# Second mixture of experts: empty experts left out of the later twelve, and a bulk row load moved behind a weight load

## Chip, cores and metric

The kernel runs on one core of one Trainium2 chip. The metric is the device time of one execution in microseconds (us). The runs shown of the kernel before are 920.4, 919.99 and 923.69 us, median 920.4.

## What is computed

A graph network of 625 nodes with 256 features, in two layers. Each layer adds a graph attention part, a mixer part and, last, a mixture of experts. Only the mixtures matter here. The first has 8 experts with a hidden width of 1024, the second 16 experts with a hidden width of 512; each token goes to the two experts with the highest gate values. Cut from the reference (second mixture):

```python
gate_logits = x @ gate_w + gate_b
topk_vals, topk_idx = jax.lax.top_k(gate_logits, K)          # K = 2 of E = 16
topk_w = jax.nn.softmax(topk_vals, axis=-1)
h = jax.nn.relu(jnp.einsum('bsh,ehf->bsef', x, w1) + b1)
expert_out = jnp.einsum('bsef,efh->bseh', h, w2) + b2
sel = jnp.take_along_axis(expert_out, topk_idx[:, :, :, None], axis=2)
moe = jnp.sum(topk_w[..., None] * sel, axis=2)
y = x + moe                                                   # then a layer norm, the output
```

The reference on its fixed inputs gives the second mixture's experts 0 to 15 these numbers of tokens: 1, 0, 24, 68, 15, 0, 225, 46, 176, 4, 7, 0, 0, 342, 342, 0 (1250 in all).

## The kernel before

Each mixture (`moe` on every engine, m = 0 and 1) runs in these steps.

- **Routing.** TensorE makes the gate values (line 1566), VectorE takes the top two (lines 1050 to 1053), TensorE sums up ranks (lines 1571 and 1573), and VectorE works out, for each expert, its tokens (line 1084), its number of chunks of 128 rows (lines 1086 to 1091; an expert without tokens has one chunk as well), the first slot of each expert by a doubling scan (lines 1093 to 1100), and each token's two slots (lines 1101 to 1108).
- **Rows to slots.** POOL scatters the rows to the DRAM tensor `expert_in` with ten indirect DMAs (line 498). The first chunks (two in the first mixture, three in the second: `DIRECT`) are not read back: VectorE writes one-hot matrices (lines 1117 and 1123) and TensorE makes the rows by products (lines 1585 and 1592).
- **Loads.** SP waits for all ten scatters (line 367) and issues three loads of rows (line 369): the next chunk, the chunks up to the sixth (`HEAD`), and the rest, which is 19 chunks (2432 KB) in the second mixture.
- **Expert loop.** For e = 0, 1, ... each engine reads the expert's number of chunks from `chunk_i` into a register and loops over them. TensorE (lines 1605 to 1639) waits for the expert's weights, does the up products (by the helper at line 1319), turns the next chunk (line 1601) and does the down products (line 1638). ScalarE copies the next chunk's rows (line 697) and does its half of the ReLU with the bias `moe_b1` (line 721). VectorE does the other half (line 1152), copies the turned chunk (line 1138) and keeps the result (line 1160). SP (lines 373 to 388) waits for each result, stores it to `expert_out` (line 380) and, after the last chunk of an expert, issues the next weights.
- **Weights.** The second mixture's weights lie in four places, expert e in place e % 4 (`load_expert`, lines 352 to 356: two DMAs of 512 KB). Experts 0 to 3 are loaded well before the mixture; expert e + 4 is loaded once expert e's results are stored.
- **End.** SP waits for all stores (line 389); POOL gathers the slots with ten indirect DMAs (line 506); VectorE adds them up (lines 1164 to 1171), and the last layer norm and the output follow.

All loads and stores of SP leave by one DMA queue in the order in which they are issued. Nothing but the semaphores sets the order between engines.

```python
                for c0, c1, name in row_groups(m):
                    sp.dma_start(x_all[m][:, c0 * D:c1 * D].rearrange("p (c d) -> p c d", d=D),
                                 xs[c0 * P:c1 * P].rearrange("(c p) d -> p c d", p=P)).then_inc(S[name], 16)
```

Of the kernel before, what the change touches and what calls it, by code (L numbers as in the profile page):

```python
# [23 lines left out]
NT = 5  # L24
# [31 lines left out]
DIRECT = (2, 3)  # L56

# [27 lines left out]
def build(nc, t):  # L85
    ctx = ExitStack()
    with ctx:
        def sb(name, shape, dt=F32):
            return ctx.enter_context(nc.sbuf_tensor(name, shape, dt))
# [87 lines left out]
        chunk_ends = sb("chunk_ends", [P, NT - 1])  # L177
        exceeds = sb("exceeds", [P, E1, NT - 1])
        chunk_n = sb("chunk_n", [P, E1])
        scan_a = sb("scan_a", [P, E1])  # L180
        scan_b = sb("scan_b", [P, E1])
# [99 lines left out]
        def expert_down(h, u):  # L281
# [19 lines left out]
                 "hT_filled hT_kept qk_min qk_exp qk_ready qk_filled num_filled num_kept chosen_ready ranks_filled slots_ready "  # L301
# [8 lines left out]
        def _(sp):  # L310
# [52 lines left out]
            def moe(m, experts):  # L363
# [9 lines left out]
                for e in range(experts):  # L373
                    n = sp.value_load(chunk_i[0:1, e:e + 1], min_val=1, max_val=NT)
# [8 lines left out]
                    if m == 0 and e + 2 < E0:  # L383
                        load_ff(DEPTH + e + 2, t["moe0_w1"][e + 2], t["moe0_w2"][e + 2])
                    elif m == 0 and e + 2 == E0:
                        load_ff(DEPTH + E0, t["mix1_w1"], t["mix1_w2"])
                    elif m == 1 and e + 4 < E1:
                        load_expert(e + 4)
# [5 lines left out]
            load_expert(1)  # L394
            load_expert(3)
            sp.wait_ge(S["down_filled"], BANKS * (DEPTH + 1))
            load_expert(0)
            load_expert(2)
# [9 lines left out]
        def _(pool):  # L408
# [24 lines left out]
            pool.iota(chunk_ends[:], pattern=[[P, NT - 1]], base=P, channel_multiplier=0, allow_small_or_imprecise_dtypes=True)  # L433
# [1400 lines left out]
```

## Time and profile before

| | |
|---|---|
| median of the runs | 920.4 us |
| the profiled execution | 918.48 us, its span 916.8 us |
| mean granted TensorE clock | 0.965 of full speed |
| TensorE (PE) busy | 782.3 us, 85% |
| VectorE (DVE) busy | 482.3 us, 53% |
| ScalarE (ACT) busy | 296.0 us, 32% |
| POOL busy | 133.8 us, 15% |
| DMA, mean | 83 GB/s |
| second mixture: routing begins, last store issued | 770, 891 us |

Times in the rows are from the start of the span. PEld is TensorE's weight load, which lies beside its matmuls. A name with a q (PEldq, DVEq, SPq) is that engine's sequencer: register work, loads of registers, branches and the issue of DMAs, none of which is counted as busy. In the chain that ended last each piece is what the next one waited for; "issue" is time in which the engine waited for nothing that the profile shows.

### The profile page before, as it was taken

The page shows a single profiled execution, that of the slowest core. Times are in us where ns is not written, and L with a number is a line of the kernel's source. Part 1 is how long each engine was busy: PE and PEld are TensorE (multiplying, and loading weights), DVE is VectorE, ACT ScalarE, POOL GpSimd, SP SyncE. Part 2 cuts the span into 40 slices and gives each one's busy share as a digit, 9 for nine tenths or more (in the row PEclk, how much of TensorE's full clock was granted, in tenths as well). Part 3 has the DMA queues.
Part 4 walks back from the last instruction along what each step waited for, and adds up shares of the span by engine and source line. Part 5 has one row for each costly group of instructions (what it writes and reads, how often), then busy time and mean ns, then how long its engine had stood idle before and what let it go on. Part 6 is the DMA issues. An engine that isn't in the chain of part 4 may idle for free.

```text
span 916.8 us, 13713 instructions
## 1 busy us (share of the span) xinstructions
PE 782.3 (85%) x4221; PEld 575.5 (63%) x4221; DVE 482.3 (53%) x1290; ACT 296.0 (32%) x609; POOL 133.8 (15%) x119
## 2 busy tenths in 40 slices
PE   5777788998999899989989899496899798869990
PEld 3333346786678667855768799366575354668880
DVE  4888873336444534450252222368659996623335
ACT  1466544413341334213012222001149580113320
POOL 4000001010101010104040000410008400510004
PEclk9999999999999999999999999899999799989995
DMA  9900001000300030021215543420002000196612
GB/s 347 368 11 0 0 5 42 1 0 1 138 1 1 0 139 1 1 73 65 92 58 196 201 187 124 135 96 0 1 1 93 0 1 1 53 336 221 218 36 85
DMA packets 31157, 76.24 MB, mean 83 GB/s; under 512 B 2937, under 2 KB 21506, under 8 KB 27138
## 3 DMA queue, kind: packets, MB, share of 16 engines
q1 hardware_dynamic: 29186, 70.34, 21.3%
q0 software_dynamic: 1920, 5.25, 1.8%
q8 instruction: 29, 0.48, 0.2%
q14 instruction: 22, 0.18, 0.1%
HBM read 60.52 MB, written 15.06 MB: 82 GB/s over the span
## 4 chain that ended last, share of the span: by engine, by line
PE 62%; DVE 18%; POOL 5%; issue 5%; DMA 4%; ACT 4%; DVEq 2%; SPq 1%; ACTq 0%; POOLq 0%
PE mps L1319 33%; PE gps L1638 8%; PE gps L1319 6%; PE mps L1730 3%; PE mps L1331 3%; PE gps L1397 3%; POOL expert_in L498 2%; PE gps L1361 2%; DVE arena L931 2%; DMA ff_w<-in_moe_w 2%; DVE arena L1190 2%; PE mps L1343 1%; DVE graph L888 1%; DVE arena L935 1%; POOL graph L506 1%
## 5 line engine op out<-in xcount | busy, mean ns | idle before, releaser
L1319 PE MATMUL mps<-q_T,ff_w 128*128 128x128 f32 x800 | 97.9, 280 | 10.2 <-issue 10.1
L1319 PEld LDWEIGHTS mps<-q_T,ff_w 128*128 128x128 f32 x800 | 95.4, 195 | 16.1 <-issue 14.9
L1638 PE MATMUL gps<-ff_w,att_T 128*128 128x256 f32 x400 | 92.7, 381 | 0.1
L931 DVE TENSOR_TENSOR arena<-arena 128x640 f32<-128x640 f32 x55 | 52.2, 961 | 72.9 <-ACT arena L619 62.3
L1319 PE MATMUL mps<-normed_T,ff_w 128*128 128x512 f32 (+1 forms) x288 | 82.3, 441 | 3.4 <-DVE normed_T L818 2.7
L1319 PE MATMUL mps<-ff_w,arena 128*128 128x256 f32 x360 | 79.0, 381 | 4.3 <-ACT arena L554 4.3
L1638 PEld LDWEIGHTS gps<-ff_w,att_T 128*128 128x128 f32 x400 | 73.5, 191 | 8.8 <-ACT att_T L721 0.3
L1319 PEld LDWEIGHTS mps<-ff_w,arena 128*128 128x128 f32 x360 | 68.1, 190 | 14.2 <-ACT arena L554 5.3
L1397 PE MATMUL gps<-graph 128*128 128x512 bf16 x352 | 64.1, 308 | 13.9 <-DVE graph L888 7.6
L419 POOL TENSOR_SCALAR var_eps<-mv 128x5 f32<-128x5 f32 x14 | 3.8, 268 | 462.5 <-DVE mv L803 458.5
L1152 DVE TENSOR_SCALAR att_T<-mps,moe_b 128x128 f32<-128x128 f32 x100 | 32.5, 348 | 73.5 <-PE mps L1319 73.4
L1319 PEld LDWEIGHTS mps<-normed_T,ff_w 128*128 128x128 f32 x288 | 44.9, 193 | 39.4 <-issue 34.9
L721 ACT ACTIVATE att_T<-mps,moe_b 128x128 f32<-128x128 f32 x100 | 33.3, 365 | 110.4 <-PE mps L1319 110.4
L1331 PE MATMUL mps<-zero_b 128*128 128x512 bf16 x206 | 51.2, 401 | 11.5 <-DMA arena<-expert_out,slot_i 11.5
L888 DVE TENSOR_SCALAR graph<-iota,edge_f 128x640 bf16<-128x640 f16 x176 | 59.7, 381 | 1.3 <-PE gps L1397 1.3
L1397 PEld LDWEIGHTS gps<-graph 128*128 128x128 bf16 x352 | 23.3, 99 | 54.0 <-DVE graph L888 47.2
L1730 PE MATMUL mps<-arena,gat_w 128*33 128x512 f32 (+1 forms) x160 | 48.1, 458 | 6.3 <-DVE arena L935 6.3
L1160 DVE COPY arena<-gps 128x256 f32 x36 | 15.3, 424 | 71.2 <-PE gps L1638 71.2
L1319 PE MATMUL mps<-mix_w,normed_T 128*128 128x256 f32 x200 | 44.7, 382 | 3.4 <-DVE normed_T L818 2.8
L935 DVE SCALAR_TENSOR_TENSOR arena<-arena,graph 128x640 f32<-128x640 f32 x55 | 46.5, 862 | 0.0
L1331 PEld LDWEIGHTS mps<-zero_b 128*128 128x128 bf16 x206 | 20.7, 103 | 36.5 <-DMA arena<-expert_out,slot_i 12.0
L1319 PEld LDWEIGHTS mps<-mix_w,normed_T 128*128 128x128 f32 x200 | 37.6, 190 | 9.4 <-DVE normed_T L818 3.8
(315 smaller groups left out, 1197.9 us busy)
## 6 DMA issues: line engine op xcount, KB each, us to landing
ff_w<-in_moe_w SPq DMA_DIRECT2D x16, 1024.0 KB, 6.9
ff_w<-in_moe_w SPq DMA_DIRECT2D x32, 512.0 KB, 5.2
ff_w<-in_ff_w SPq DMA_DIRECT2D x8, 1024.0 KB, 10.9
expert_out<-arena SPq DMA_DIRECT2D x36, 128.0 KB, 1.7
mix_w<-in_mix_w SPq DMA_DIRECT2D x4, 1024.0 KB, 4.9
expert_in<-arena SPq DMA_DIRECT2D x1, 3456.0 KB, 25.3
expert_out<-arena SPq DMA_DIRECT2D x1, 3456.0 KB, 30.3
graph<-expert_in SPq DMA_DIRECT2D x1, 2432.0 KB, 10.3
```

The lines of the kernel that those rows point to most:

```text
L498: pool.indirect_dma_start(xs, bass.IndirectOffsetOnAxis(ap=slot_i[:, s, i:i + 1], axis=0), normed[:, i, :], None).then_inc(S["scattered"], 16)
L721: ins = act.activation(hid_chunk[:, j, :], mps[:, 1024 * h + q * P:1024 * h + (q + 1) * P], ACT.Relu, bias=moe_b1[:, m, e * 4 * Q + j:e * ...
L888: dve.tensor_scalar(hot_src[:, s, :], iota[0:EP, :], edge_f[:, 0, c], None, ALU.is_equal)\
L931: dve.tensor_tensor(p1[:, i, :], p1[:, i, :], p2(i), ALU.max).then_inc(S["prob2_taken"], 1)
L935: dve.scalar_tensor_tensor(out=p1[:, i, :], in0=p1[:, i, :], scalar=1.0, in1=count_src[:, i, :], op0=ALU.min, op1=ALU.mult).then_inc(S["pr ...
L1152: ins = dve.tensor_scalar(hid_chunk[:, j, :], mps[:, c:c + P], moe_b1[:, m, e * 4 * Q + j:e * 4 * Q + j + 1], 0.0, ALU.add, ALU.max)
L1190: ins = dve.tensor_tensor_reduce(prob[:, i, :], gps[:, 0:NP], no_edge[:, i, :], 1.0, NOEDGE * 2, ALU.add, ALU.max, hmax[:, i, h:h + 1])
L1319: ins = pe.matmul(out[:, c:c + w], lhsT, rhs[:, c:c + w], start=(n == 0), stop=(n == len(pairs) - 1))
L1331: pe.matmul(mps[:, b * 512:(b + 1) * 512], zero_b[:, 0:P], zero_b[:], start=True, stop=True)
L1397: ins = pe.matmul(gps[:, c:c + w], hot_dst[:, s, :], hot_src[:, s, c:c + w], start=False, stop=False, skip_group_check=True)
L1638: ins = pe.matmul(gps[:, 512:512 + D], hid_chunk[:, j, :], wd[:, j, :], start=(j == 0), stop=(j == J - 1))
L1730: ins = pe.matmul(mps[0:DH + 1, c:c + n], xh[:, s, h, :], head_prob[h % 2][:, s, c:c + n], start=(s == 0), stop=(s == NT - 1))
```

## The change

The chunk count of the second mixture's experts 4 to 15 may now be 0. Its first four experts run as before, with at least one chunk each. VectorE then works out a ranked order: `rank_i` row 0 holds chunk counts, row 1 expert numbers, of the experts that have chunks, in ascending order; the unused places say expert 0 with one chunk. Positions 4 and up run four at a time: `quads` rounds (1, or 2 where more than 12 experts have chunks), then a last four. Expert number, weight address in DRAM and bias column come from registers. The third load of rows is issued by SP behind the weight load that follows expert 0's store, in both mixtures.

```diff
@@ build @@
-        chunk_ends = sb("chunk_ends", [P, NT - 1])
-        exceeds = sb("exceeds", [P, E1, NT - 1])
+        chunk_from = sb("chunk_from", [P, E1, NT])
+        exceeds = sb("exceeds", [P, E1, NT])
...
-        scan_a = sb("scan_a", [P, E1])
-        scan_b = sb("scan_b", [P, E1])
+        scan_a = sb("scan_a", [P, 2, E1])
+        scan_b = sb("scan_b", [P, 2, E1])
@@ sync @@
-            def load_expert(e):
-                half = slice(e % 4 // 2 * KD * H1, (e % 4 // 2 + 1) * KD * H1)
-                sp.dma_start(ff_w1[:, e % 2, half], t["moe1_w1"][e]).then_inc(S["expert_loaded%d" % (e % 4)], 16)
-                sp.dma_start(ff_w2[:, e % 2, half], t["moe1_w2"][e]).then_inc(S["expert_loaded%d" % (e % 4)], 16)
+            def load_expert(u, e):
+                half = slice(u // 2 * KD * H1, (u // 2 + 1) * KD * H1)
+                sp.dma_start(ff_w1[:, u % 2, half], t["moe1_w1"][bass.ds(e, 1)][0]).then_inc(S["expert_loaded%d" % u], 16)
+                sp.dma_start(ff_w2[:, u % 2, half], t["moe1_w2"][bass.ds(e, 1)][0]).then_inc(S["expert_loaded%d" % u], 16)
+            def load_ranked(u, p):
+                load_expert(u, sp.value_load(rank_i[0:1, 1, bass.ds(p, 1)], min_val=0, max_val=E1 - 1))
...
-                for c0, c1, name in row_groups(m):
+                for group in row_groups(m)[:2]:
+                    load_rows(*group)
...
+                if m == 0:
+                    for e in range(E0):
+                        store_chunks(chunk_i[0:1, e:e + 1])
+                        if e + 2 < E0:
+                            load_ff(DEPTH + e + 2, t["moe0_w1"][e + 2], t["moe0_w2"][e + 2])
...
+                        if e == 0:
+                            load_rows(*row_groups(m)[2])
+                else:
+                    sp.wait_ge(S["order_ready"], 1)
+                    for u in range(RING):
+                        store_chunks(chunk_i[0:1, u:u + 1])
+                        load_ranked(u, RING + u)
+                        if u == 0:
+                            load_rows(*row_groups(m)[2])
+                    quads = sp.value_load(quads_i[0:1, 0:1], min_val=1, max_val=E1 // RING - 2)
+                    with sp.Fori(0, quads) as q:
+                        for u in range(RING):
+                            store_chunks(rank_i[0:1, 0, bass.ds(q * RING + (RING + u), 1)])
+                            load_ranked(u, q * RING + (2 * RING + u))
+                    for u in range(RING):
+                        store_chunks(rank_i[0:1, 0, bass.ds(quads * RING + (RING + u), 1)])
@@ gpsimd @@
-            pool.iota(chunk_ends[:], pattern=[[P, NT - 1]], base=P, channel_multiplier=0, allow_small_or_imprecise_dtypes=True)
+            link(pool.iota(chunk_from[:], pattern=[[0, E1], [P, NT]], base=0, channel_multiplier=0, allow_small_or_imprecise_dtypes=True))
+            link(pool.memset(chunk_from[:, 0:RING, 0:1], -1.0))
@@ scalar, and in the same way vector @@
+                for e in range(E0 if m == 0 else RING):
+                    run_expert(chunk_i[0:1, e:e + 1], e)
+                if m == 1:
+                    act.wait_ge(S["order_ready"], 1)
+                    quads = act.value_load(quads_i[0:1, 0:1], min_val=1, max_val=E1 // RING - 2)
+                    with act.Fori(0, quads) as k:
+                        for u in range(RING):
+                            run_expert(rank_i[0:1, 0, bass.ds(k * RING + (RING + u), 1)], ranked(k * RING + (RING + u)))
+                    for u in range(RING):
+                        run_expert(rank_i[0:1, 0, bass.ds(quads * RING + (RING + u), 1)], ranked(quads * RING + (RING + u)))
...
-                                                     bias=moe_b1[:, m, e * 4 * Q + j:e * 4 * Q + j + 1])
+                                                     bias=moe_b1[:, m, bass.ds(e * (4 * Q) + j, 1)])
@@ vector, routing @@
+                counted = exceeds[:, 0:experts, 1 - m:NT]
...
-                dve.tensor_scalar(chunk_i[:, 0:experts], chunk_n[:, 0:experts], 1.0, None, ALU.add)
+                dve.tensor_scalar(chunk_i[:, 0:experts], chunk_n[:, 0:experts], 1.0 - m, None, ALU.add)
+                if m == 1:
+                    dve.tensor_copy(scan_a[:, 1, 1:experts], exceeds[:, 0:experts - 1, 0])
...
@@ vector, behind the one-hot matrices @@
+                if m == 1:
+                    square = [P, E1, E1]
+                    rank, filled = a[:, 1, :], exceeds[:, :, 0]
+                    same = flat(x_mix[:])[:, 0:E1 * E1].rearrange("p (k e) -> p k e", e=E1)
+                    taken = flat(x_mix[:])[:, E1 * E1:3 * E1 * E1].rearrange("p (v k e) -> p v k e", k=E1, e=E1)
+                    dve.tensor_copy(rank_values[:, 0, :], chunk_n[:])
+                    dve.tensor_tensor(rank_values[:, 1, :], iota_f[:], filled, ALU.mult)
+                    dve.tensor_tensor(quads_f[:], rank[:, E1 - 1:E1], filled[:, E1 - 1:E1], ALU.add)
+                    link(dve.tensor_tensor(same, rank[:, None, :].broadcast_to(square), iota_f[:, :, None].broadcast_to(square), ALU.is_equal))
+                    for v in range(2):
+                        ins = dve.tensor_tensor(taken[:, v], same, rank_values[:, v, None, :].broadcast_to(square), ALU.mult)
+                    link(ins)
+                    dve.tensor_scalar(quads_i[:], quads_f[:], float(3 * RING), 1.0, ALU.is_gt, ALU.add)
+                    link(dve.tensor_reduce(rank_f[:], taken, AX.X, ALU.add))
+                    dve.tensor_scalar(rank_i[:, 0, :], rank_f[:, 0, :], 1.0, None, ALU.max)
+                    dve.tensor_copy(rank_i[:, 1, :], rank_f[:, 1, :]).then_inc(S["order_ready"], 1)
@@ tensor @@
+                    for u in range(RING):
+                        pe.wait_ge(S["expert_loaded%d" % u], 32)
+                        run_expert(u, chunk_i[0:1, u:u + 1])
+                    pe.wait_ge(S["order_ready"], 1)
+                    quads = pe.value_load(quads_i[0:1, 0:1], min_val=1, max_val=E1 // RING - 2)
+                    with pe.Fori(0, quads) as q:
+                        pe.reg_add(loads_no, loads_no, 32)
+                        for u in range(RING):
+                            pe.wait_ge(S["expert_loaded%d" % u], pe.snap(loads_no))
+                            run_expert(u, rank_i[0:1, 0, bass.ds(q * RING + (RING + u), 1)])
+                    pe.reg_add(loads_no, loads_no, 32)
+                    for u in range(RING):
+                        pe.wait_ge(S["expert_loaded%d" % u], pe.snap(loads_no))
+                        run_expert(u, rank_i[0:1, 0, bass.ds(quads * RING + (RING + u), 1)])
```

## Rows read from the trace of the kernel before

**Rows 1.** Busy time by stretch: us; PE, PEld, DVE, ACT, POOL; granted clock; DMA share; GB/s
```profile
810.00:820.00 10.00, 3.64 (x20) 3.12 (x18) 1.13 (x4) 0.78 (x2) 0.00 (x0) 0.79 1.06 393
820.00:830.00 10.00, 10.00 (x63) 9.26 (x63) 3.36 (x9) 2.67 (x7) 0.00 (x0) 0.86 0.81 295
```
**Rows 2.** Chain that ended last, from the scatters to the last chunk: start, us, what
```profile
803.29 0.33 SPq L369
...
804.14 0.47 SPq L369
...
805.73 2.02 SPq L380
...
809.24 8.08 DMA ff_w<-in_moe_w
817.32 1.27 issue
818.58 3.75 PE mps L1319 x16
...
824.52 1.78 PE mps L1319 x16
...
828.26 1.95 PE mps L1319 x16
...
832.15 1.78 PE mps L1319 x16
...
888.35 1.74 PE gps L1638 x8
```
**Rows 3.** Wait, from 780 us on: us in total, times, longest
```profile
PE mps L1319 <- issue: 6.5, 2, 6.4
```
**Rows 4.** Line 356, second half of an expert's weights, whole mixture: issue to landing
```profile
DMA to landing us min/median/max: 4.5/5.7/10.9
```
**Rows 5.** Line 369, the second mixture's three row loads, us to landing
```profile
DMA to landing us min/median/max: 2.0/3.0/10.3
```
**Rows 6.** Chain that ended last, in the first mixture
```profile
504.98 7.58 DMA ff_w<-in_moe_w
```
**Rows 7.** Reading a chunk count and register work, whole run: ns min/median/max
```profile
L1144 DVEq TENSOR_LOAD <-chunk_i x24: 300/304/315, 470.9 to 886.5; - x24
L1144 DVEq FUSED_REGOPS  x24: 205/205/224, 471.3 to 886.9; - x24
...
L886 DVEq FUSED_REGOPS  x88: 57/70/81, 24.8 to 126.2; - x88
...
L1614 PEldq COMPARE_BRANCH  x36: 67/78/231, 477.2 to 888.8; - x36
```
**Rows 8.** Instructions in order of time around one change of expert
```profile
886.11 2.02 PE L1319 MATMUL mps<-q_T,ff_w 128*128 128x128 f32 x16
886.34 0.42 DVE L1160 COPY arena<-gps 128x256 f32 x1 [1.38 <-PE gps L1638]
...
887.39 0.35 DVE L1152 TENSOR_SCALAR att_T<-mps,moe_b 128x128 f32<-128x128 f32 x1 [0.63 <-PE mps L1319]
...
888.18 1.89 PE L1638 MATMUL gps<-ff_w,att_T 128*128 128x256 f32 x8
```
**Rows 9.** Start of the run, instructions in order of time
```profile
2.67 0.15 POOL L433 IOTA chunk_ends<- 128x4 f32 x1
...
5.88 1.73 DVE L825 BATCH_NORM_STATS2 stats<-x_res 128x6 f32<-128x256 f32 x5 [5.88 <-POOL v_tok L456]
```
**Rows 10.** Routing and first chunk, instructions in order of time
```profile
785.03 0.24 DVE L1102 TENSOR_TENSOR first_hot<-first_hot,slot 128x80 f32<-128x80 f32 x1
...
791.28 0.87 DVE L1123 SCALAR_TENSOR_TENSOR arena<-iota,slot_f,arena 128x256 f32<-128x256 f16 x2
...
796.04 0.35 DVE L1152 TENSOR_SCALAR att_T<-mps,moe_b 128x128 f32<-128x128 f32 x1 [3.88 <-PE mps L1319]
```
**Rows 11.** Costliest groups of the page: the widest tensor-tensor of VectorE
```profile
L931 DVE TENSOR_TENSOR arena<-arena 128x640 f32<-128x640 f32 x55 | 52.2, 961 | 72.9 <-ACT arena L619 62.3
```

More of the change, by code:

```diff
@@ L56 @@
 DIRECT = (2, 3)
+RING = 4
 COLS = {}
@@ L367, in moe, with load_rows, store_chunks @@
                 sp.wait_ge(S["scattered"], 16 * 2 * NT * (m + 1))
-                for c0, c1, name in row_groups(m):
+                def load_rows(c0, c1, name):
                     sp.dma_start(x_all[m][:, c0 * D:c1 * D].rearrange("p (c d) -> p c d", d=D),
                                  xs[c0 * P:c1 * P].rearrange("(c p) d -> p c d", p=P)).then_inc(S[name], 16)
+                for group in row_groups(m)[:2]:
+                    load_rows(*group)
                 at = sp.alloc_register("sp_slot%d" % m)
                 sp.reg_mov(at, 0)
-                for e in range(experts):
-                    n = sp.value_load(chunk_i[0:1, e:e + 1], min_val=1, max_val=NT)
+                def store_chunks(count):
+                    n = sp.value_load(count, min_val=1, max_val=NT)
                     with sp.Fori(0, n):
@@ L709, in moe, with run_expert @@
                     link(act.activation(x_all[m][:, c * D:(c + 1) * D], rows_bank(c), ACT.Copy))
-                for e in range(experts):
-                    n = act.value_load(chunk_i[0:1, e:e + 1], min_val=1, max_val=NT)
+                def run_expert(count, e):
+                    n = act.value_load(count, min_val=1, max_val=NT)
                     with act.Fori(0, n):
@@ L1142, in moe, with run_expert @@
                 dve.reg_add(turned_no, turned_no, 1)
-                for e in range(experts):
-                    n = dve.value_load(chunk_i[0:1, e:e + 1], min_val=1, max_val=NT)
+                def run_expert(count, e):
+                    n = dve.value_load(count, min_val=1, max_val=NT)
                     with dve.Fori(0, n):
@@ L1161, in moe, with ranked @@
                         dve.reg_add(at, at, D)
+                def ranked(p):
+                    return dve.value_load(rank_i[0:1, 1, bass.ds(p, 1)], min_val=0, max_val=E1 - 1)
+                for e in range(E0 if m == 0 else RING):
+                    run_expert(chunk_i[0:1, e:e + 1], e)
+                if m == 1:
+                    dve.wait_ge(S["order_ready"], 1)
+                    quads = dve.value_load(quads_i[0:1, 0:1], min_val=1, max_val=E1 // RING - 2)
+                    with dve.Fori(0, quads) as k:
+                        for u in range(RING):
+                            run_expert(rank_i[0:1, 0, bass.ds(k * RING + (RING + u), 1)], ranked(k * RING + (RING + u)))
+                    for u in range(RING):
+                        run_expert(rank_i[0:1, 0, bass.ds(quads * RING + (RING + u), 1)], ranked(quads * RING + (RING + u)))
                 dve.wait_ge(S["moe_bias_filled"], m + 1)
@@ L1604, in moe, with run_expert @@
                 pe.reg_add(kept_no, kept_no, 1)
-                for e in range(experts):
-                    if m == 0:
-                        r, u = DEPTH + e, (DEPTH + e) % 2
-                        pe.wait_ge(S["ffw_loaded%d" % u], 32 * (r // 2 + 1))
-                    else:
-                        u = e % 4
-                        pe.wait_ge(S["expert_loaded%d" % u], 32 * (e // 4 + 1))
+                def run_expert(u, count):
                     wu, wd = expert_up(width, u), expert_down(width, u)
-                    n = pe.value_load(chunk_i[0:1, e:e + 1], min_val=1, max_val=NT)
+                    n = pe.value_load(count, min_val=1, max_val=NT)
                     with pe.Fori(0, n):
@@ L1639, in moe @@
                         ins.then_inc(S["y_filled"], 1)
+                if m == 0:
+                    for e in range(E0):
+                        r, u = DEPTH + e, (DEPTH + e) % 2
+                        pe.wait_ge(S["ffw_loaded%d" % u], 32 * (r // 2 + 1))
+                        run_expert(u, chunk_i[0:1, e:e + 1])
+                else:
+                    loads_no = pe.alloc_register("pe_loads")
+                    pe.reg_mov(loads_no, 32)
+                    for u in range(RING):
[5 more added lines that the diff above has]
+                        pe.reg_add(loads_no, loads_no, 32)
+                        for u in range(RING):
+                            pe.wait_ge(S["expert_loaded%d" % u], pe.snap(loads_no))
+                            run_expert(u, rank_i[0:1, 0, bass.ds(q * RING + (RING + u), 1)])
+                    pe.reg_add(loads_no, loads_no, 32)
+                    for u in range(RING):
+                        pe.wait_ge(S["expert_loaded%d" % u], pe.snap(loads_no))
+                        run_expert(u, rank_i[0:1, 0, bass.ds(quads * RING + (RING + u), 1)])
                 for i in range(NT):
```

44 lines of the change are left out of this document (24 added, 20 removed).

## The prediction

> **What bounds it now.** Read first the busy time by stretch, for where TensorE is not full: in the second mixture it is busy 3.64 of 10 us between 810 and 820, at a granted clock of 0.79, then full again [rows 1]. The chain that ended last says why [rows 2]. The ten scatters end at 803.29. SP issues the three row loads, the last at 804.14, then a store of expert 0's result that takes 2.02 us to issue behind them, and then expert 4's weights; the second half, issued at 809.24, lands 8.08 us later at 817.32, and TensorE begins expert 4's chunk at 818.58. It had stood still for 6.4 us [rows 3], so from 812.2. An unhindered second half lands in 4.5 us [rows 4]: the other 3.6 us are the queue behind the 2432 KB of rows, whose landing is the longest of the three loads, 10.3 us [rows 5], against a landing of 2.0 for the first. From 818.58 on TensorE ends every wait: the chain goes chunk after chunk to 890.09 [rows 2].
>
> The chunks after the stall have these prices [rows 2]. The first one, expert 4's, takes 824.52 - 818.58 = 5.94 us: its up products need 3.75 us where others need 1.78 to 2.02, with the lower granted clock of the stretch [rows 1, 2]. The other 17 take 890.09 - 824.52 = 65.57 us, 3.86 each. A chunk that begins an expert costs about 0.15 us more than its neighbour (3.89 against 3.74, starts at 828.26 and 824.52; expert 5's, which also begins one, is the odd cheap one).
>
> **Part 1, the chunks that go.** The token counts of the reference give 22 chunks with the minimum of one, and the trace has 22 of them. Experts 5, 11, 12 and 15 of the later twelve have no token, so 18 chunks are left; expert 1, also empty, stays. The closest that a token comes to choosing one of these is 0.26 in gate value (worked out from the reference), far over what rounding does. With the four forced ones 12 experts have chunks, `quads` is 1 + (12 > 12) = 1, and positions 4 to 11 are filled without a dummy. Four chunks are worth 4 x 3.86 = 15.4 us if TensorE stays the bound. The weight loads fall from 12 to 8, at no gain: they already come in time after the stall.
>
> **Part 2, the moved row load.** Before SP can store expert 0's result it issues two row loads instead of three, and the store should take the usual 0.36 us, not 2.02 with the big load in front. But the weights now need a register read on SP, about 0.6 us. I put the first half's issue at 806.6, the second's at 807.1, where the trace has 809.24 for the second [rows 2]. It lands 4.5 us on [rows 4], at 811.6: just before TensorE wants it, at 812.2. So the 6.4 us stall at expert 4 shrinks to 1 us or less.
>
> It does not vanish, it moves. The rows' data now follow expert 4's. In the trace the rows land at 804.14 + 10.3 = 814.4 and the weights 2.9 us behind them (1.18 MB with a store); the rows themselves hold the queue for some 7.2 us (10.3 less about 3 of fixed time and smaller loads ahead, an estimate) [rows 5]. After the change: 811.6 + 7.2 = 818.8 for the rows, + 2.9 = 821.7 for the next weights (expert 6's), which are issued long before, about 810.5. TensorE is done with expert 4's chunk at 817, stands still for 6 us, and begins expert 6 at 821.7 + 1.27 (landing to start [rows 2]) + 0.1 = 823.1. In either order the queue has to move the rows and two experts' weights by then, and now it has little to do from 804.5 to 807. The next weights, 3 us apart, come in time for a chunk pair of 7.5 us. Bounds for this start: 821.5, if nothing is lost to the order, and 825.5, if SP is held up again in issuing.
>
> The clock will fall as before, since the standstill is as long (6.4 us before): again 5.94 us for the first chunk. Then 12 chunks at 3.86, 46.3 us. Without part 3 the last chunk ends at 823.1 + 5.94 + 46.3 = 875.3, against 890.1: 14.8 us less.
>
> In the first mixture the big load (11 chunks) goes behind expert 2's weights, issued at 490.1. Its rows are needed at about 515, and the stall there ends with weights issued at 504.98 that take 7.58 us [rows 6], when the rows have long landed in either order. Nothing; if the rows were late, up to 1 us.
>
> **Part 3, what an expert's change costs.** Reading a count takes a register load of 304 ns, register work of 205 ns and an assertion [rows 7], with gaps 0.6 us. TensorE's sequencer runs ahead of the array by about that much, which is why only 0.15 us shows. New on TensorE: a computed address and a computed wait, each like the 57 to 70 ns of a computed operand [rows 7], with gaps 0.2 us, all exposed. VectorE gets a second read (0.64 us), two addresses and a bias column (0.1 each with its gap): 0.95 us. At a change of expert VectorE begins its first ReLU 1.28 us after TensorE begins (887.39 against 886.11) and TensorE asks for it at 888.18, 2.07 us after [rows 8]. With the change it ends at 1.28 + 0.95 + 0.35 + 0.05 = 2.63 us, so TensorE waits 0.55 us, its own 0.2 us inside it. ScalarE gets the same reads, but its copied rows are wanted nearly 2 us later, and within an expert the bias column's 0.1 us has 0.5 us of room. Bounds for a change of expert: 0.2 (TensorE's alone) and 1.1 us (all of VectorE's and gaps twice as long). Of the eight ranked experts, expert 4 and 6 read under the stall; six pay 0.5: 3.0 us.
>
> A page prices the read higher. The Trainium skill (DMA: Bandwidth & Descriptors, section Latency and other measured facts) puts a floor of about 600 ns on a `tensor_load`; the trace's 304 ns speak against it here [rows 7]. By the page VectorE would have 0.3 us more at each change, and the sum would come out some 2 us higher.
>
> **Part 4, small costs on the path.** VectorE's routing gets wider scans and one more copy: some 12 instructions wider by up to 16 values, 0.02 us each at most, and 0.1: 0.25 us, and the scatters wait for it. On POOL the table of chunk limits grows from 4 to 80 values with a dependent memset ahead of everything: the iota of 0.15 us stands early in the run, and VectorE's first work waits for POOL until 5.88 [rows 9]: 0.3 us (between 0.1 and 0.5). VectorE's ranking, behind the one-hot matrices, is three products of 256 values, 0.47 us each between the 0.24 of 80 values and the 0.96 of 640 [rows 10, 11], a sum over 512, 0.8, and seven small ones, 1.2: 3.4 us. They lie in its 3.88 us of idle time ahead of the first ReLU (792.15 to 796.04 [rows 10]); were that cover gone, chunk 0 would be late by the excess, still hidden, since SP takes up its result only at 805.7.
>
> **Sum.** -14.8 + 3.0 + 0.25 + 0.3 = -11.2 us, against the profiled execution's 918.48 (1.7 around the span, unchanged): 907.3. The median of the runs lies 1.9 higher, so 920.4 - 11.2 = **909.2 us**. A measurement of this kernel tells a change of about 0.5%, 4.6 us, from none.
>
> **Rivals.** (1) *VectorE's register work becomes the bound.* A change of expert costs 1.1 us and the 6 other chunks 0.2 each: 6.6 + 1.2 in place of 3.0, 4.8 us more, 914. For it: VectorE's first ReLU has only 0.44 us left at a change of expert [rows 8]. Against: computed operands cost 57 to 70 ns [rows 7]. (2) *The second stall stays away:* rows and weights share the queue so that expert 6's weights land by 817. Six us and the clock's 2 come back: 901. For it: nothing; against: expert 4's 8.08 us behind the rows [rows 2]. (3) *Slower: code fetched at branches.* The ranked loops' bodies lie far apart, and a jump has to wait for code as for a small DMA, 2.0 us as the first row load [rows 5]. Twelve chunks behind the stall with one such branch each: +24, less 11.2: 933. It decides for slower from 1.3 us per chunk (11.2 + 4.6 over 12). Against: 36 branches of TensorE's expert loop took at most 231 ns [rows 7], and with `quads` 1 the outer loop never jumps back. The Trainium skill (Runtime: NRT & Kernel Launch, section Instruction fetch mechanics) has such a rule: a taken branch whose target is out of the fetched window stalls for a fetch. (4) *It doesn't do what it says:* one more expert counted as chosen, `quads` 2, 16 positions, 22 chunks again and 14 dearer changes: about 925. Against: the margin of 0.26.
>
> **Chances.** Forecast 0.72 (its own range, by the bounds of start and change of expert, 905.5 to 913.5), rival 1 0.15, rival 2 0.06, rival 3 0.04, rival 4 0.01, and 0.02 for small losses that eat the gain. Range 904.5 to 914.5. Under 915.8: the forecast, rival 2 and four fifths of rival 1, 0.90; within 0.5%: 0.05; slower: 0.05.
>
> **What would show it.** 18 copies of results (line 1160) in the second mixture; the big load issued at about 807.8; TensorE idle 1 us or less before expert 4 and about 6 before the next; up products of 3.75 us once; changes of expert at 4.4 us and other chunks at 3.74; from the last scatter to the last chunk's end 75 us instead of 86.8. The forecast is wrong if the second standstill is under 3 or over 9 us, if an expert's change costs over 1.1 us, or if a chunk within an expert is longer than 3.8.

## The result and the profile after

The changed kernel takes 915.87 us (median of 14 runs, 912.25 to 919.25) against 922.45 for the kernel before in the same 14 rounds: 6.6 us less. The ratio is 0.9925, 95% interval 0.9901 to 0.9949. A second series gave 0.9914 (0.9888 to 0.9940). So it is faster, by 4.7 to 9.1 us, where 11.2 were forecast. The kernel before was itself slower in these rounds than in the three runs on which the forecast stood (median 920.4); on that base the ratio gives 913.5 us. The profiled execution takes 912.41 us, its span 910.7. The measured 915.87 lies above the forecast range (904.5 to 914.5).

The chain that ended last, of the changed kernel: start, us, what.

```profile
805.85 0.33 SPq L380
...
807.75 0.36 SPq L395
...
809.53 0.38 SPq L364
809.95 0.43 SPq L380
...
811.37 3.93 SPq L395
...
816.68 8.86 DMA ff_w<-in_moe_w
825.54 1.23 issue
826.77 3.75 PE mps L1402 x16
...
833.17 1.78 PE mps L1402 x16
...
841.67 0.08 DVE arena L1229
...
843.68 0.36 DVE att_T L1221
844.04 0.14 issue
844.17 1.97 PE gps L1716 x8
```

Beside [rows 2]: the store that took 2.02 us to issue takes 0.36 (line 395), and the first ranked weights leave at 809.53, 3.68 us after the first row load, where it had been 5.95. Then comes the big row load (809.95), and now the store of expert 1's result is held up for 3.93 us behind it. The weights that TensorE waits for are the next ones, expert 6's, issued at 816.68 and landed at 825.54. The up products of 3.75 us stand there again, once. At 841.67 something new is on the chain: VectorE's sequencer and its ReLU (line 1221), at a change of expert.

Busy time by stretch, changed kernel (columns as in rows 1): the hole has moved 10 us on, it has not gone.

```profile
810.00:820.00 10.00, 8.46 (x56) 7.45 (x56) 2.85 (x8) 2.30 (x6) 0.00 (x0) 1.00 1.03 336
820.00:830.00 10.00, 3.77 (x18) 3.40 (x17) 0.77 (x2) 0.78 (x2) 0.00 (x0) 0.75 1.04 408
830.00:840.00 10.00, 9.59 (x59) 8.49 (x59) 3.55 (x10) 2.67 (x7) 0.00 (x0) 0.91 0.29 112
```

The waits of the mixture, in order of their sum: the 6.2 us are the one standstill, against 6.4 in [rows 3]; the other four of the first line are expert 4 (1.0 us) and the starts of experts 7, 9 and 14 (0.3, 0.6 and 0.3).

```profile
PE mps L1402 <- issue: 8.4, 5, 6.2
...
PE gps L1716 <- DVE att_T L1221: 2.3, 4, 1.1
```

A change of expert in order of time, of the changed kernel, to set beside [rows 8]. TensorE's up products begin at 841.43. VectorE's first ReLU begins 2.25 us after them (1.28 before), and TensorE's down products 2.74 us after them (2.07 before).

```profile
841.43 2.02 PE L1402 MATMUL mps<-q_T,ff_w 128*128 128x128 f32 x16
...
841.67 0.42 DVE L1229 COPY arena<-gps 128x256 f32 x1 [1.62 <-PE gps L1716]
...
843.68 0.64 DVE L1221 TENSOR_SCALAR att_T<-mps,moe_b 128x128 f32<-128x128 f32 x2 [1.58 <-PE mps L1402]
...
844.17 1.53 PE L1716 MATMUL gps<-ff_w,att_T 128*128 128x256 f32 x6 [0.50 <-DVE att_T L1221]
```

The change before it, to expert 7, looks different on TensorE, which begins its up products 0.29 us late, but not on VectorE:

```profile
837.05 0.42 DVE L1229 COPY arena<-gps 128x256 f32 x1 [1.26 <-PE gps L1716]
...
837.19 2.02 PE L1402 MATMUL mps<-q_T,ff_w 128*128 128x128 f32 x16 [0.29 <-issue]
...
839.06 0.66 DVE L1221 TENSOR_SCALAR att_T<-mps,moe_b 128x128 f32<-128x128 f32 x2 [1.58 <-PE mps L1402]
```

VectorE's register work begins when it has issued the copy of the last result. All six changes behind the standstill, from the same kind of rows, in us:

| to expert | result copy | first ReLU | between them | ReLU to next result copy | copy to copy | TensorE idle before its up products |
|---|---|---|---|---|---|---|
| 7 | 837.05 | 839.06 | 2.01 | 2.61 | 4.62 | 0.29 |
| 8 | 841.67 | 843.68 | 2.01 | 2.61 | 4.62 | none |
| 9 | 850.02 | 852.22 | 2.20 | 2.61 | 4.81 | 0.61 |
| 10 | 854.83 | 856.85 | 2.02 | 2.61 | 4.63 | none |
| 13 | 859.46 | 862.02 | 2.56 | 2.61 | 5.17 | none |
| 14 | 872.09 | 874.11 | 2.02 | 2.61 | 4.63 | 0.26 |

The whole change is VectorE's time from its copy to its ReLU and a constant 2.61 us; whether TensorE began its up products late does not enter. Before the change the copy and the ReLU lay 887.39 - 886.34 = 1.05 us apart [rows 8].

The executions differ by several us ahead of the first mixture (below), so parts of the change are compared over one **stage**: from the second mixture's first scatter to its last result copy. In the profile of before these two rows are

```profile
787.17 1.13 POOL L498 DMA_INDIRECT expert_in<-normed,slot_i  x1 [15.83 <-DVEq L1109]
...
890.23 0.42 DVE L1160 COPY arena<-gps 128x256 f32 x1 [1.38 <-PE gps L1638]
```

which makes 890.23 - 787.17 = 103.06 us, and after the change

```profile
789.61 1.13 POOL L531 DMA_INDIRECT expert_in<-normed,slot_i  x1 [16.02 <-DVEq L1161]
...
884.18 0.42 DVE L1229 COPY arena<-gps 128x256 f32 x1 [1.26 <-PE gps L1716]
```

94.57 us: 8.5 less. The last column below is the mean distance from one result copy to the next where a new expert's first chunk begins, behind the standstill.

| kernel | ratio to before (95%) | first scatter of mixture 1 / 2, us | stage, us | change of expert, us |
|---|---|---|---|---|
| before | | 467.3 / 787.2 | 103.06 | 3.9 |
| before_again | 0.9990 (0.9972 to 1.0009) | 472.8 / 794.9 | 103.37 | 3.9 |
| changed | 0.9925 (0.9901 to 0.9949) | 469.6 / 789.6 | 94.57 | 4.75 |
| after_again | 0.9914 (0.9888 to 0.9940) | 472.6 / 791.3 | 94.81 | |
| tables_alone | 1.0019 (0.9998 to 1.0040) | 470.5 / 790.0 | 103.41 | 3.9 |
| tables_late | 0.9921 (0.9897 to 0.9945) | 469.8 / 789.5 | 94.80 | 4.75 |
| rows_alone | 1.0020 (1.0001 to 1.0039) | 471.5 / 793.6 | 103.25 | 3.9 |
| ranks_alone | 0.9899 (0.9881 to 0.9916) | 470.5 / 790.1 | 93.33 | 4.75 |
| number_fixed | 0.9858 (0.9826 to 0.9891) | 470.6 / 790.8 | 88.54 | 4.2 |
| unchecked | 0.9849 (0.9822 to 0.9875) | 469.6 / 789.6 | 88.07 | 4.1 |
| rows_split | 0.9849 (0.9821 to 0.9877) | 473.8 / 796.2 | 87.06 | 4.8 |
| split_unchecked | 0.9771 (0.9742 to 0.9800) | 470.7 / 790.9 | 81.65 | 4.1 |
| split_unchecked_late | 0.9742 (0.9717 to 0.9767) | 473.0 / 795.1 | 81.81 | |

### The profile page after: what moved, and what is told of

It is laid out like the page before. It is cut to its first block, busy times and chain, and to the rows that moved or that the text cites. A ratio compares the mean times of both kernels' runs of the same rounds, so it can differ in the third digit from the quotient of the medians.

```text
span 910.7 us, 13501 instructions
## 1 busy us (share of the span) xinstructions
PE 770.3 (85%) x4094; PEld 565.9 (62%) x4118; DVE 479.1 (53%) x1286; ACT 291.4 (32%) x598; POOL 134.3 (15%) x120
## 3 DMA queue, kind: packets, MB, share of 16 engines
q0 software_dynamic: 1920, 5.25, 1.8%
## 4 chain that ended last, share of the span: by engine, by line
PE 60%; DVE 18%; issue 6%; POOL 5%; ACT 4%; DMA 4%; DVEq 2%; SPq 1%; ACTq 1%; POOLq 0%
PE mps L1402 31%; PE gps L1716 7%; PE gps L1402 6%; PE mps L1831 3%; PE mps L1414 3%; PE gps L1480 3%; POOL expert_in L531 2%; PE gps L1444 2%; DVE arena L979 2%; DMA ff_w<-in_moe_w 2%; DVE arena L1273 2%; PE mps L1426 1%; DVE graph L936 1%; DVE arena L983 1%; POOL graph L539 1%
## 5 line engine op out<-in xcount | busy, mean ns | idle before, releaser
L1402 PE MATMUL mps<-q_T,ff_w 128*128 128x128 f32 x736 | 89.9, 280 | 11.7 <-issue 11.7
L1402 PEld LDWEIGHTS mps<-q_T,ff_w 128*128 128x128 f32 x736 | 88.0, 195 | 16.7 <-issue 15.6
L1716 PE MATMUL gps<-ff_w,att_T 128*128 128x256 f32 x368 | 86.0, 383 | 2.9 <-DVE att_T L1221 2.3
L1480 PE MATMUL gps<-graph 128*128 128x512 bf16 (+1 forms) x342 | 63.4, 314 | 15.3 <-ACT graph L619 8.6
L1716 PEld LDWEIGHTS gps<-ff_w,att_T 128*128 128x128 f32 x368 | 68.0, 192 | 12.7 <-ACT att_T L755 3.9
L1221 DVE TENSOR_SCALAR att_T<-mps,moe_b 128x128 f32<-128x128 f32 x92 | 29.3, 348 | 73.2 <-PE mps L1402 73.1
L755 ACT ACTIVATE att_T<-mps,moe_b 128x128 f32<-128x128 f32 x92 | 30.3, 364 | 101.2 <-PE mps L1402 101.2
L1414 PEld LDWEIGHTS mps<-zero_b 128*128 128x128 bf16 x206 | 21.1, 105 | 37.4 <-DMA arena<-expert_out,slot_i 11.9
## 6 DMA issues: line engine op xcount, KB each, us to landing
graph<-expert_in SPq DMA_DIRECT2D x1, 2432.0 KB, 12.7
```

The lines of the kernel that those rows point to most:

```text
L755: ins = act.activation(hid_chunk[:, j, :], mps[:, 1024 * h + q * P:1024 * h + (q + 1) * P], ACT.Relu, bias=moe_b1[:, m, bass.ds(e * (4 * Q ...
L1221: ins = dve.tensor_scalar(hid_chunk[:, j, :], mps[:, c:c + P], moe_b1[:, m, bass.ds(e * (4 * Q) + j, 1)], 0.0, ALU.add, ALU.max)
L1402: ins = pe.matmul(out[:, c:c + w], lhsT, rhs[:, c:c + w], start=(n == 0), stop=(n == len(pairs) - 1))
L1414: pe.matmul(mps[:, b * 512:(b + 1) * 512], zero_b[:, 0:P], zero_b[:], start=True, stop=True)
L1480: ins = pe.matmul(gps[:, c:c + w], hot_dst[:, s, :], hot_src[:, s, c:c + w], start=False, stop=False, skip_group_check=True)
L1716: ins = pe.matmul(gps[:, 512:512 + D], hid_chunk[:, j, :], wd[:, j, :], start=(j == 0), stop=(j == J - 1))
```

## Experiments

Theory A at the outset had three parts: the chunks that go are the gain; the row move only says which expert waits; a change of expert costs 0.8 us, set by VectorE's register work. A fourth, that POOL's longer start makes the run 2 us later, was set against chance.

**The row move alone** (run rows_alone, from the kernel before):

```diff
-                for c0, c1, name in row_groups(m):
-                    sp.dma_start(...)
+                for group in row_groups(m)[:2]:
+                    load_rows(*group)
...
                     elif m == 1 and e + 4 < E1:
                         load_expert(e + 4)
+                    if e == 0:
+                        load_rows(*row_groups(m)[2])
```

> The kernel before with the row move alone: the big load of rows behind the weights that follow expert 0's store, 22 chunks as before. Theory A (the queue's bytes set the second standstill, the order of the two only says which expert waits): TensorE waits 1 us or less for expert 4 and 6 to 8 us for expert 5; expert 5 begins at 823 to 825 against 824.5, so the time is within 1.5 us of before. Rival (the move takes a standstill away): 4 to 6 us faster. Rival on the other side (SP, held up in issuing behind the big load, sends the next weights late): expert 5 begins after 826 and the run is over 1.5 us slower.

The stage is 103.25 us, 0.2 more than before. The ratio 1.0020 is 1.8 us (interval 0.1 to 3.6), a little over the expected 1.5; the stage shows that at most 0.2 of it can lie in the second mixture. The wait and its place, in the waits and the chain of that run:

```profile
PE mps L1325 <- issue: 6.8, 1, 6.8
```

```profile
819.05 9.44 DMA ff_w<-in_moe_w
828.48 1.10 issue
829.59 3.52 PE mps L1325 x16
```

One standstill as before, 6.8 us for 6.4, one expert later. The move is worth nothing by itself, and the first rival falls. Expert 5 begins 829.59 - 793.65 = 35.9 us behind the first scatter, 37.4 before (824.52 - 787.17), so the rival on the other side, a late start, falls too. It begins sooner, but its chunk is now the one at the low clock.

**The ranked order alone** (run ranks_alone, from the changed kernel):

```diff
-                for group in row_groups(m)[:2]:
+                for group in row_groups(m):
                     load_rows(*group)
...
-                        if u == 0:
-                            load_rows(*row_groups(m)[2])
```

> The changed kernel with the big row load back in its old place, ahead of the first store; the ranked order stays. Theory A (nearly all of the gain is the four chunks that go, less 0.8 to 0.9 us at each change of expert; the row move is worth nearly nothing): within 1.5 us of the changed kernel, ratio to before 0.991 to 0.994, one standstill of 6 to 7 us ahead of expert 4, none after. Rival (the row move carries a good part of the gain): 3 us or more slower than the changed kernel.

The stage is 93.33 us, 1.24 less than with the move (1.5 less than after_again); the median 912.07 us is the lower one too, with a ratio just under the expected span. Its chain around the standstill:

```profile
808.93 1.90 SPq L395
...
812.26 8.70 DMA ff_w<-in_moe_w
820.96 1.33 issue
822.29 3.55 PE mps L1398 x16
```

So the whole gain is the ranked order, and the row move takes 1.2 us of it back. With the move expert 6 begins 37.2 us behind the first scatter (826.77 - 789.61), without it 38.0 (828.09 - 790.14), 0.8 sooner; but then its chunk is the one at the low clock, and TensorE takes 6.4 us to its next up products where ranks_alone takes 4.35 (828.09 to 832.44).

The big load's issue and landing in the changed kernel and in ranks_alone:

```profile
graph<-expert_in SPq DMA_DIRECT2D x1, 2432.0 KB, 12.7
```

```profile
graph<-expert_in SPq DMA_DIRECT2D x1, 2432.0 KB, 10.0
```

It lands 2.7 us later after its issue with the move, with 1024 KB of weights ahead of it, but the queue as a whole is not slower. The rows and the two experts' weights together take 825.54 - 809.07 = 16.5 us from the first issue to the last landing in the changed kernel, and 815.36 + 8.5 - 807.23 = 16.6 in ranks_alone, where the second of the two weights are

```profile
815.36 0.38 SPq L364 DMA_DIRECT2D ff_w<-in_moe_w  x1
```

```profile
DMA to landing us min/median/max: 8.5/8.5/8.5
```

What differs is when the first of them leaves: 19.5 us behind the first scatter with the move (809.07), 17.1 without (807.23). In between the queue has only a store of 128 KB. That these 2.4 us are what makes the move a loss is worked out from the traces; no run tests it.

**POOL's table** (tables_alone: the kernel before with the change's table; tables_late: the changed kernel with it moved behind):

```diff
+            link(pool.iota(chunk_from[:], pattern=[[0, E1], [P, NT]], ...))
+            link(pool.memset(chunk_from[:, 0:RING, 0:1], -1.0))
```

> The kernel before with one piece of the change: POOL's table of chunk limits grown from 4 to 80 values, with its dependent memset, at its place early in the run. Theory A (the later start shifts the stretch in which TensorE still runs at its lower clock, and the shift grows): VectorE's first work at 6.5 us instead of 5.88, the first graph work some 2 us later than before, and the run 1.5 to 2.5 us longer. Theory B (only the 0.6 us are the table's; the rest of the 2.3 us by which the changed kernel was late at its first mixture is chance of that execution): 0.4 to 0.8 us longer, and the shift at 480 us as often under 1 us as over.

> The changed kernel with the table's two instructions moved behind the signal for which VectorE's first work waits. Theory A: 1.5 to 2.5 us faster than the changed kernel, so a ratio to the kernel before of about 0.990. Theory B: 0.6 us faster than the changed kernel, ratio about 0.992.

VectorE's first work begins at 6.50 us in tables_alone and at 5.78 in tables_late: the table costs its 0.6 us there. The 80 values cost POOL 0.46 us and the dependent memset the rest, as the changed kernel's order of time shows beside [rows 9]:

```profile
2.65 0.46 POOL L465 IOTA chunk_from<- 128x80 f32 x1
3.17 0.10 POOL L466 MEMSET chunk_from<- 128x4 f32 x1
...
6.47 1.73 DVE L873 BATCH_NORM_STATS2 stats<-x_res 128x6 f32<-128x256 f32 x5 [6.35 <-POOL v_tok L489]
```

The further 1.7 us of the shift are not the table's. tables_late starts 0.1 us earlier than the kernel before and is still 2.5 us later at its first scatter; rows_alone, which has the code of the kernel before up to there, is 4.2 us later. Two more profiles settle it:

> The kernel before, unchanged, once more: another profile of it. Theory B of run tables_alone (the stretch ahead of the first mixture varies from execution to execution by several us in either kernel): its first scatter comes after 469 us, where the profile before had 467.3, and from the second mixture's first scatter to its last result it takes 103.0 to 103.5 us again. Rival (the kernel before always gets there by 467 to 468 us, and the change delays it by 2 to 3 us): 468 us or less.

> The changed kernel, unchanged, once more. From the second mixture's first scatter to its last result 94.3 to 95.1 us, whatever the stretch ahead of the first mixture takes; ratio to before 0.990 to 0.994, its distance from run ranks_alone 1 to 2 us.

The kernel before, run again, has its first scatter at 472.81 us, where its first profile had 467.32, and its stage is 103.37:

```profile
472.81 1.26 POOL L498 DMA_INDIRECT expert_in<-normed,slot_i  x1 [14.43 <-DVEq L1109]
```

So the profiled execution on which the forecast stood was an early one, by 5.5 us against this one, in a stretch that the change hardly touches. In the time itself the table's 0.6 us can't be told: the ratio 1.0019 is 1.7 us, which alone would lie in theory A's span, but the interval reaches from 0.9998 to 1.0040 and rows_alone, without the table, has 1.0020. tables_late is at 0.9921, as theory B has it. after_again is as expected, 94.81.

**What a change of expert costs** (number_fixed and unchecked, both from ranks_alone):

```diff
 # number_fixed, on VectorE and ScalarE
-                            run_expert(rank_i[0:1, 0, bass.ds(k * RING + (RING + u), 1)], ranked(k * RING + (RING + u)))
+                            run_expert(rank_i[0:1, 0, bass.ds(k * RING + (RING + u), 1)], RING + u)
...
-                        run_expert(rank_i[0:1, 0, bass.ds(quads * RING + (RING + u), 1)], ranked(quads * RING + (RING + u)))
+                        run_expert(rank_i[0:1, 0, bass.ds(quads * RING + (RING + u), 1)], 2 * RING + u)
...
 # unchecked, on TensorE, VectorE and ScalarE
-                    n = dve.value_load(count, min_val=1, max_val=NT)
+                    n = nc.s_assert_within(dve.value_load(count), 1, NT, skip_runtime_bounds_check_because="VectorE writes 1 to 5 here")
```

number_fixed leaves out the read of the expert's number, so the experts behind a gap take the bias of another; as the position is now known when the program is built, the address of the number and the computed bias column go as well.

> The kernel of run ranks_alone (ranked order, big row load in its old place), in which VectorE and ScalarE no longer read the ranked expert's number: the bias column is that of the position, so the experts behind a gap get another expert's bias. Theory (VectorE's register work sets the price of a change of expert): a chunk that begins an expert takes 4.0 to 4.2 us from result to result, against 4.65 in ranks_alone, seven times, so 3 to 4 us less in all. Rival (TensorE's own sequencer, or SP, sets it): 4.5 us or more, and under 1 us gained.

> The kernel of run ranks_alone with all reads of counts and numbers on TensorE, VectorE and ScalarE made without the check of their bounds (about 205 + 23 ns of register work each, with gaps 0.3 us). Theory (VectorE's two reads in a row are the price): 0.5 to 0.6 us less at each of seven changes of expert, 3 to 4 us in all, ratio to before 0.985 to 0.987. Rival (the load of the register itself, 0.3 us, is what counts, and the checks lie beside other work): under 1.5 us.

Both are clear: the stage is 88.54 us without the number and 88.07 without the checks, 4.8 and 5.3 less than ranks_alone, more than expected of either. The order of time at a change of expert in number_fixed:

```profile
839.75 2.02 PE L1398 MATMUL mps<-q_T,ff_w 128*128 128x128 f32 x16 [0.16 <-issue]
840.92 0.35 DVE L1217 TENSOR_SCALAR att_T<-mps,moe_b 128x128 f32<-128x128 f32 x1 [0.76 <-PE mps L1398]
...
841.83 1.46 PE L1712 MATMUL gps<-ff_w,att_T 128*128 128x256 f32 x6
```

VectorE begins 1.17 us after TensorE and the down products 2.08 us after, as in [rows 8]; a change of expert still takes 4.1 us, not 3.9. VectorE no longer sets it: 840.92 - 839.74 (its copy) + 2.61 would be 3.8. Now TensorE's 0.16 us ahead of its up products shows, its own dearer read. In unchecked the reads themselves stay and only their checks go; the down products begin 2.20 us after the up products:

```profile
838.30 1.95 PE L1400 MATMUL mps<-q_T,ff_w 128*128 128x128 f32 x16
...
840.50 1.75 PE L1714 MATMUL gps<-ff_w,att_T 128*128 128x256 f32 x7
```

Here VectorE's ReLU comes 1.39 us behind its copy of the result (838.62 to 840.01), 0.62 less than the 2.01 of the changed kernel and of ranks_alone; with the constant 2.61 us that makes the 4.0 us that this change takes. So VectorE's register work is the price, and its two checks are 0.6 us of it. Both rivals fall: number_fixed leaves TensorE and SP as they are, and the loads of the registers stay in unchecked. Both edits relieve ScalarE as well as VectorE; that it is VectorE's work that counts rests on the table of six changes, where its distance from copy to ReLU gives each of them. At seven changes unchecked saves 4.6 of its 5.3 us; the checks went from the experts 0 to 3 and the first mixture too.

**The rows in two loads** (run rows_split, from the changed kernel; split_unchecked adds the edit of unchecked; split_unchecked_late adds that of tables_late):

```diff
-                    (HEAD, chunks_of((E0, E1)[m]), "x_rest_loaded"))
+                    (HEAD, HEAD + 4, "x_rest_loaded"), (HEAD + 4, chunks_of((E0, E1)[m]), "x_tail_loaded"))
...
                         if e == 0:
                             load_rows(*row_groups(m)[2])
+                            load_rows(*row_groups(m)[3])
...
                         if u == 0:
                             load_rows(*row_groups(m)[2])
+                        if u == 3:
+                            load_rows(*row_groups(m)[3])
```

> The changed kernel with the big row load cut in two: chunks 6 to 9 behind the weights that follow expert 0's store, the other 15 chunks behind those that follow expert 3's. Theory (the second standstill is the queue's: expert 6's weights wait for 2432 KB of rows of which 1920 KB are not needed yet): both standstills under 1.5 us, the up products of 3.75 us gone as well, 7 to 9 us faster than the changed kernel, ratio to before 0.983 to 0.985. Rival (the bytes must pass in any case, so the standstill only moves on to a later expert or to the copy of chunk 10's rows): a wait of 3 us or more behind expert 7, and under 4 us gained.

> Both: the row load cut in two and the reads without their bounds check. Theory: the two gains lie at different places and add up, 10 to 13 us faster than the changed kernel, ratio to before 0.978 to 0.981. Rival (with the reads cheaper TensorE asks for weights sooner and meets the queue): less than the larger of the two gains plus 1 us.

> The kernel of run split_unchecked with POOL's table behind the signal for which VectorE's first work waits. Theory: that work begins at 5.8 us instead of 6.5, and 0.6 us are gained, too little to be told by the time: ratio 0.975 to 0.979. Rival (a later start shifts the clock's stretches too): 2 us or more gained, ratio under 0.975.

Busy time by stretch of rows_split, whose mixture begins 6.5 us later than the changed kernel's:

```profile
820.00:830.00 10.00, 7.94 (x52) 6.52 (x50) 2.58 (x9) 2.30 (x6) 0.00 (x0) 1.00 1.01 367
830.00:840.00 10.00, 9.32 (x59) 8.22 (x60) 3.25 (x10) 2.30 (x6) 0.00 (x0) 1.00 1.05 369
```

The DMA share stays at 1.0 as after the change, but TensorE works beside it, at a granted clock of 1.00 in every stretch from 810 to 880 us. The longest wait ahead of an expert's up products is 1.1 us, at expert 4. The stage is 87.06 us, 7.5 less: about 5 of it the standstill and the rest the clock's. No later expert waits for long (at most 0.25 us over the usual change, at expert 7). The bytes are the same; what counted was that 1920 KB that nobody needed yet stood ahead of 1024 KB that were needed. In split_unchecked the stage is 81.65 us, 12.9 less than the changed kernel's, and the two gains of 7.5 and 5.3 add up. It takes 900.9 us, with a ratio of 0.9771, a little under the expected 0.978; split_unchecked_late 900.53, with 0.9742, just under the 0.975 of its rival. But the medians are 0.4 us apart, the intervals of the two overlap and their stages are alike, so what the late table gives there is not told apart. Either beats both kernels.

## Why the prediction was right and wrong, step by step

The forecast 909.2 us was 6.7 us under the measured 915.87. Of these, 3.3 us lie in the stage, most of them at the changes of expert (part 3); 2.05 are the base (922.45 for 920.4); 0.25 are the start and the routing; the other 1.1 are not attributed and are within the interval.

- **Part 1, chunks that go: right.** 18 result copies, one round of four, experts 5, 11, 12 and 15 gone. Within an expert a chunk takes 3.73 us from result to result; the sum took 3.86 for each of the 12, 0.1 too much for six of them.
- **Part 2, the moved load: mechanism right, one term too small.** The first ranked weights were forecast to leave 3.8 us after the row loads begin (they did after 3.7) and to land 4.5 us on (4.6). TensorE then stood still 1.0 us ahead of expert 4 and 6.2 us ahead of expert 6. The term that was mis-sized is "the rows themselves hold the queue for some 7.2 us": they land at 809.95 + 12.7 = 822.65, 8.5 us behind the weights' landing at 814.1. From the first scatter, expert 6 was forecast to begin at 823.1 - 787.17 = 35.9 us and began at 826.77 - 789.61 = 37.2. By the forecast's own terms the move, with the ranked order in both, was worth nothing (without it 818.58 + 5.94 + 13 x 3.86 + 7 x 0.5 = 878.2, with it 875.3 + 3.0 = 878.3); it loses 1.2 us. SP was held up for 3.93 us, which the upper bound named, but the weights still landed 2.9 us behind the rows: the queue, not SP, set the time. In the first mixture the move gives nothing, as forecast: from the first scatter to the last result copy 111.8 us with it, 111.6 in ranks_alone.
- **The first chunk behind it: 0.5 us too cheap.** 826.77 to 833.17 is 6.4 us, 5.94 were taken: part of its down products ran at the lower clock too.
- **Part 3, a change of expert: the main miss.** VectorE's own work was sized right: 1.05 + 0.95 = 2.00 us from its copy to its ReLU were forecast, 2.01 measured, and TensorE's 0.2 us do vanish beside it, as forecast. The step that failed is the way from that ReLU on. The sum took 0.35 + 0.05 us to the down products, and these as in the kernel before; they begin 0.49 us after the ReLU begins, 0.14 after it ends, and take 1.97 us in the chain, for 1.74 where nothing holds them up [rows 2]. So the wait is 0.67 us at expert 8, not 0.55, which the sum rounded to 0.5, and an ordinary change costs 0.73 more than the 3.89 of before. The second part of the miss is that VectorE's time is not the same at every change: 2.20 us at expert 9, behind the loop over four, and 2.56 at expert 13, where one register load took 480 ns and 0.40 us of idle time stand ahead of it. Every run that keeps both reads shows 5.17 to 5.20 us there, and those without the number or the checks 4.1 and 4.0; why this change is the dear one stays open. The six take 28.5 us, against 26.2 in the sum. Their mean cost of 0.85 us lies between the forecast and its upper bound of 1.1; expert 13 alone lies over it. The trace speaks against the Trainium skill's floor of 600 ns for a `tensor_load` (DMA: Bandwidth & Descriptors, section Latency and other measured facts): seven of VectorE's eight loads of ranked counts took about 0.3 us. That its price would have put the sum 2 us higher, near what was measured, is chance.
- **Part 4: small costs about right.** The table cost 0.6 us for the forecast 0.3, just over its upper bound of 0.5. From VectorE's first top-two to the first scatter it takes 9.60 us for 9.43. VectorE's ranking takes 2.5 us for the forecast 3.4 and is hidden: it ends 2.1 us before the first ReLU, which waits for TensorE. Chunk 0's result comes 0.8 us later behind the scatter than before, but with TensorE's granted clock at 0.66 from 790 to 795 us (1.00 in the same stretch before); in after_again, at 1.00, it comes as before. Chunk 2's is within 0.15 us in either.

```profile
796.87 0.17 DVE L1201 CAST rank_i<-rank_f 128x16 int32<-128x16 f32 x1
799.14 0.35 DVE L1221 TENSOR_SCALAR att_T<-mps,moe_b 128x128 f32<-128x128 f32 x1 [2.10 <-PE mps L1402]
```

- **Over the stage** 91.3 us were forecast (103.06 - 14.8 + 3.0), 94.57 measured: 1.2 for the start of expert 6, 0.5 for its chunk, 1.6 for the rest (2.3 at the changes, less 0.8 within experts). The stated range was narrower than its own bounds, which added up reach 909.2 + 2.4 (start of expert 6) + 6 x 0.6 (changes) = 915.2 us.
- **The base.** The sum ran against one execution whose first part was early, and against a median of three runs; the kernel before measures 921 to 923 us in the longer series. That is why 915.87 lies above the range and the ratio times 920.4 inside it. The stage gains 8.5, the start and the routing give back 0.8: 7.7 us, which both measured ratios allow (their intervals reach from 4.7 to 9.1 and from 5.5 to 10.3 us).
- **The rivals.** Rival 1 was the direction of the miss, and VectorE is the bound at a change of expert, though computed operands were not its cause: it asked 0.2 us of each chunk within an expert, and those cost nothing. Rivals 2, 3 and 4 did not come about: the standstill is there, no jump cost 2 us (the longest new gap at a change of expert is 0.6 us), and there are 18 chunks.

## What to carry to other kernels

Where a load stands in a queue's way, moving it behind one transfer moves the wait behind the next: ask which of its bytes are needed by when, and cut it there. Look also at when the first transfer can leave: here the same bytes left 2.4 us later in the new order. Register work at a change of work item is priced at the engine that has the least idle time before it is asked for something. Count it from what that engine has to finish first (here its copy of the last result), follow it to the next such point, and leave out what another engine does beside it. Before a sum is made against one profile, look at how much the untouched part of the kernel varies between executions.

## What the runs showed of the hardware

- A register read with its bounds check takes 0.3 us for the load and about as much for the check; without the checks of VectorE's two reads a change of expert was 0.65 us shorter.
- Behind the 2432 KB of rows the next DMA of SP took 1.9 to 3.9 us to issue instead of 0.36. The same load took 9.7 to 10.3 us to land behind small row loads only, and 12.5 to 12.9 behind 1024 KB of weights. Rows and two experts' weights together took 16.5 us in the changed kernel and 16.6 in ranks_alone.
- The granted clock fell in standstills of 5.8 to 7.0 us, and behind them the up products took 3.5 to 3.75 us instead of 1.8 to 2.0. In rows_split, where the longest wait ahead of an expert was 1.1 us, it was 1.00 from 810 to 880 us.
- Up to the first mixture's first scatter, executions took 467.3 to 473.8 us. The two profiles of the kernel before, 5.5 us apart, differ there in the granted clock as well. Why one execution goes another way than the next stays open.
